# A reordered prologue and a Newton tail in a fused attention and expert layer

## The edit

- The logits' eight columns join the value projection: tiles of 128 + 8 columns, in six groups, each group in a bank of its own. VectorE adds the logit bias group by group.
- The projections of K and Q are ordered singly; the last four of the eight stand between the first tiles of hidden rows. Bank tables and waits follow.
- The transposed selection is copied by one ScalarE instruction for all four chunks, from four partition quadrants. The mask pattern exists in four quadrants.
- The mean weights reach the hidden rows by one matmul instead of four, from two small patterns. Sums, means, spread and fold move to later tiles.
- GpSimd adds the output bias to x after the parts, not before them.
- Twenty matmuls on constants run at the start of TensorE's program; their result is not used.
- The last four units take the rough reciprocal of ScalarE and a Newton step in two VectorE instructions. The heads that VectorE multiplies there change from 11, 10, 11, 10 to 5, 4, 11, 11. The last unit's sum over heads is made by 16 matmuls, without GpSimd.

```diff
+SHARED = HT - 1
+WARM = 20
...
-            return (11, 10, 11, 10)[u - LAST_EXACT] if u >= LAST_EXACT else H
+            return (5, 4, 11, 11)[u - LAST_EXACT] if u >= LAST_EXACT else H
...
+        VL_TILES = ((0, 3), (3, 6), (6, 8), (8, 11), (11, 14), (14, 16))
+        VL_BANK = (4, 5, 6, 3, 0, 1)
...
-        SUMS, MEANS, SPREAD, FOLD = 7, 7, 9, 12
+        SUMS, MEANS, SPREAD, FOLD = 9, 9, 12, 14
...
 # ScalarE
-            first_parts(0)
+            first_part(0)
+            first_part(1)
             transposed(2)
             transposed(3)
-            second_part(0)
-            second_part(1)
-            act.wait_ge(s_lb, 1)
+            first_part(2)
+            act.wait_ge(s_lb, len(VL_TILES))
             act.activation(rt[:, 1], rt[:, 0], ACT.Exp, scale=-1.0).then_inc(s_le, 1)
-            for c in range(1, 4):
-                first_parts(c)
+            first_part(3)
...
+                if n < 2:
+                    first_part(4 + n)
+                if n == 2:
+                    second_part(0)
+                    second_part(1)
+                    first_part(6)
                     act.wait_ge(s_selT, 1)
-                    for cc in range(4):
-                        selection(cc)
+                    act.copy(selT[:, :], bank[SELT]).then_inc(s_selc, 1)
...
 # VectorE
-            scatter_values(0)
-            scatter_values(1)
-            dve.wait_ge(s_lg, 1)
+            for g in range(3):
+                logits(g)
+                scatter_values(g)
+            for g in range(3, 6):
+                logits(g)
+            for g in range(3, 6):
+                scatter_values(g)
...
             def last_reciprocals(u):
-                dve.wait_ge(s_zc, u + 2)
+                dve.wait_ge(s_rr, u + 2)
+                dve.wait_ge(s_r, LAST_EXACT // 2)
+                link(dve.tensor_tensor(newton[:, :], pair_of(neg_z, u), pair_of(r0, u), ALU.mult))
                 dve.wait_ge(s_rc, u - 2)
-                dve.reciprocal(pair_of(rr, u), pair_of(neg_z, u)).then_inc(s_rl, 1)
+                dve.scalar_tensor_tensor(pair_of(rr, u), newton[:, :], 2.0, pair_of(r0, u), ALU.add, ALU.mult
+                                         ).then_inc(s_rl, 1)
...
 # TensorE
-            pe.wait_ge(s_const, 1)
+            pe.wait_ge(s_const, 2)
+            for _ in range(WARM):
+                pe.matmul(ps_z[:, :], neg_ident[:, :], neg_ident[:, :].unsqueeze(1).broadcast_to([P, 4, P]),
+                          start=True, stop=True, skip_group_check=True)
...
+            def project_vl(g):
+                for t in range(*VL_TILES[g]):
+                    ins = pe.matmul(values_and_logits(g)[:, t - VL_TILES[g][0], :], xnT[:, P * t:P * t + P],
+                                    w_sb[:, C_V:C_V + D + E], start=True, stop=True)
                 ins.then_inc(s_vp, 1)
...
             transposes(0)
             transposes(1)
             pe.wait_ge(s_wa, 32)
+            pe.wait_ge(s_xnT, 1)
             project_qk(0)
-            logits(0)
-            logits(1)
-            project_v(0)
-            project_v(1)
+            project_qk(1)
+            pe.wait_ge(s_xnT, 2)
+            for g in range(3):
+                project_vl(g)
+            project_qk(2)
+            pe.wait_ge(s_qkf, 1)
+            project_qk(3)
             transposes(2)
             transposes(3)
-            logits(2)
-            logits(3).then_inc(s_lg, 1)
-            for c in range(1, 4):
-                project_qk(c)
-            project_v(2)
-            project_v(3)
+            pe.wait_ge(s_xnT, 3)
+            pe.wait_ge(s_qkf, 2)
+            project_vl(3)
+            pe.wait_ge(s_xnT, 4)
+            project_vl(4)
+            project_vl(5)
...
+                if n == 1:
+                    pe.wait_ge(s_qkf, 4)
+                    project_qk(4)
+                    pe.wait_ge(s_vs, 16)
+                    project_qk(5)
+                if n == 2:
+                    pe.wait_ge(s_silu, 2)
+                    project_qk(6)
+                    pe.wait_ge(s_qkf, 5)
+                    project_qk(7)
...
                 if n == SPREAD:
                     pe.wait_ge(s_mw, 1)
-                    for i in range(SHARED):
-                        ins = pe.matmul(bank[SMALL][:, 8 + i:9 + i],
-                                        sel_pat[:, :, :].rearrange("e b c -> e (b c)")[:, P * i:P * i + P],
-                                        wm[:, 2:3], start=True, stop=True)
-                    ins.then_inc(s_wh, 1)
+                    pe.wait_ge(s_half, SHARED)
+                    pe.matmul(bank[SMALL][:, 8:8 + SHARED], half_pat[:, :, :].rearrange("e b c -> e (b c)"),
+                              wm_pairs[:, :], start=True, stop=True).then_inc(s_wh, 1)
...
             for u in range(UNITS - CTX_LAG, UNITS):
-                if u == LAST + 1:
-                    pe.wait_ge(s_zc, UNITS - 1)
-                    z_sum(UNITS - 1, BODY - 1)
+                if u == UNITS - CTX_LAG:
+                    last_z_sum()
```

More of the change, by code:

```diff
@@ L94, in layer_kernel @@
         wm = sb("wm", [E, 4])
-        sel_pat = sb("sel_pat", [E, E, I])
-        far_pat = sb("far_pat", [E, E, I], BF16)
-        selT = sb("selT", [E, S], BF16)
+        pair_pat = sb("pair_pat", [E, SHARED])
+        half_pat = sb("half_pat", [E, 2, I])
+        wm_pairs = sb("wm_pairs", [E, SHARED])
+        far_pat = sb("far_pat", [P, E, I], BF16)
+        selT = sb("selT", [P, 512], BF16)
         weight_of = sb("weight_of", [P, HT - 1])
@@ L106, in layer_kernel @@
         v_st = sb("v_st", [P, 2, H, 32])
+        silu_first = v_st[:, :, :, :].rearrange("p b h c -> p b (h c)")
         k_st = sb("k_st", [ROWS, 2, H, P], BF16)
@@ L125, in layer_kernel, with silu_of @@
         hid_late = ex[:, 6:8, :].rearrange("p c (t n) -> p c t n", n=512)
+        def silu_of(n):
+            return silu_first[:, n, :] if n < 2 else silu[:, n % 2, :]
         def hid_of(c, p):
@@ L146, in layer_kernel @@
         s_cst = sem("constants_begun")
+        s_far = sem("far_pattern_quadrants")
+        s_pat = sem("pair_pattern")
+        s_half = sem("half_pattern")
         s_vz = sem("v_pad_zeroed")
@@ L164, in layer_kernel @@
         s_vs = sem("v_scattered")
-        s_lg = sem("logits_ready")
         s_lb = sem("biased_logits_ready")
@@ L213, in layer_kernel @@
         s_out = sem("output_written")
-        CONSTS = 7 + E
+        CONSTS = 5 + E
         def wait(eng, s, value):
@@ L262, in last_out_of @@
             return ps_s[:, 3 + half, 0:2 * D]
+        last_z = ps_s[:, 3, 0:P]
         def heads_of_vector(u):
-            return (11, 10, 11, 10)[u - LAST_EXACT] if u >= LAST_EXACT else H
+            return (5, 4, 11, 11)[u - LAST_EXACT] if u >= LAST_EXACT else H
         def exact(u):
@@ L281, in pair_of, with values_and_logits @@
             return t[:, (k // 2) % 2].rearrange("p k n -> p (k n)")
[L284 to L287, removed]
-        DOWN_BANK, DOWN_ORDER = 7, (2, 3, 0, 1)
-        SHARED = HT - 1
-        TILES = [(c, SHARED) for c in range(4)] + [(c, p) for c in range(4) for p in range(SHARED)]
-        SUMS, MEANS, SPREAD, FOLD = 7, 7, 9, 12
+        QK_BANK = {(0, 0): 2, (0, 1): 3, (1, 0): 7, (1, 1): 2, (2, 0): 2, (2, 1): 3, (3, 0): 6, (3, 1): 2}
+        VL_TILES = ((0, 3), (3, 6), (6, 8), (8, 11), (11, 14), (14, 16))
+        VL_BANK = (4, 5, 6, 3, 0, 1)
+        SELT, SMALL = 3, 6
+        GATE_BANK = [4, 6, 0, 4, 3, 0] + [(2, 3, 0)[n % 3] for n in range(6, 20)]
+        UP_BANK = [5, 7, 1, 5, 2, 1] + [(5, 4, 1)[n % 3] for n in range(6, 20)]
+        DOWN_BANK, DOWN_ORDER = 7, (2, 3, 0, 1)
+        TILES = [(c, SHARED) for c in range(4)] + [(c, p) for c in (0, 1, 3, 2) for p in range(SHARED)]
+        SUMS, MEANS, SPREAD, FOLD = 9, 9, 12, 14
+        def values_and_logits(g):
+            n = VL_TILES[g][1] - VL_TILES[g][0]
+            return bank[VL_BANK[g]][:, 0:n * (D + E)].rearrange("p (t c) -> p t c", c=D + E)
         def exists(u, low=0):
@@ L369, in stage_v @@
             def stage_v(kt, i2):
+                sp.wait_ge(s_g2, 2)
                 sp.dma_start(v_st[:, i2].rearrange("p h c -> p (h c)"),
@@ L397, in store @@
                 sp.dma_start(dst, o_sb[:, :, :]).then_inc(s_out, 16)
-            sp.wait_ge(s_vs, 16)
+            sp.wait_ge(s_vs, 4 * len(VL_TILES))
             sp.wait_ge(s_wk[0], 16 * PARTS)
@@ L427, in _ @@
             pool.memset(neg_ident[:, :], 0.0).then_inc(s_cst, 1)
-            pool.memset(sel_pat[:, :, :], 0.0).then_inc(s_cst, 1)
+            pool.memset(pair_pat[:, :], 0.0).then_inc(s_cst, 1)
+            pool.memset(half_pat[:, :, :], 0.0).then_inc(s_cst, 1)
             pool.memset(far_pat[:, :, :], 0.0).then_inc(s_cst, 1)
-            pool.wait_ge(s_cst, 4)
+            pool.wait_ge(s_cst, 5)
             pool.affine_select(out=ident[:, :], in_=ident[:, :], compare_op=ALU.not_equal, fill=1.0,
@@ L435, in _ @@
                                ).then_inc(s_const, 1)
[L437 to L442, removed]
```

(161 more changed lines are left out.)

1 line of the change is left out of this document (removed).

## The computation

```python
xn = (x - mean) / sqrt(var + eps)
# attention, 16 heads of 8 features
Q, K, V = (heads(xn @ W.T + b) for W, b in ((Wq, bq), (Wk, bk), (Wv, bv)))
attn = softmax(einsum('bhqd,bhkd->bhqk', Q, K) / sqrt(8), axis=1)
y = einsum('bhqk,bhkd->bhqd', attn, V).merge_heads() @ Wo.T + bo
# 8 experts of 64 hidden rows, 2 chosen for each token
s = sigmoid(xn @ gate_w.T + lb_bias)
topw, topi = top_k(s, 2); topw = topw / (topw.sum(-1) + 1e-8)
for e in range(8):
    m = topi == e
    wmean = (topw * m).sum() / max(m.sum(), 1)
    f += where(m.any(-1), mlp_e(xn) * wmean, 0)
f += shared_mlp(xn)              # silu(xn @ G.T) * (xn @ U.T) @ D.T, 128 hidden rows
return x + y + f
```

## Where the time went without the edit

| what | before |
|---|---|
| time, median of 3 runs (lowest to highest) | 1241.6 us (1239.8 to 1241.73) |
| profiled execution: its own time / its span | 1239.52 us / 1237.7 us |
| busy share: PE, DVE, POOL, ACT | 98%, 95%, 92%, 70% |
| first transpose, first score matmul (chain of waits) | 10.59 us, 74.90 us |
| first eight and next eight transpose instructions (timeline) | 2.05 us, 1.07 us |
| last product of VectorE ends (chain of waits) | 1232.05 us |

### One profiled run, no edit

How to read it: one execution, slowest core, us unless ns; L and a number is a source line. 1 busy time by engine, 2 the same in 40 slices (tenths; PEclk the granted TensorE clock), 3 DMA queues, 4 the chain that set the end, 5 groups by cost and what they waited for, 6 DMA issues and landing times.

```text
span 1237.7 us, 38896 instructions
## 1 busy us (share of the span) xinstructions
PE 1211.8 (98%) x15776; PEld 786.0 (64%) x15776; DVE 1180.5 (95%) x648; ACT 864.8 (70%) x1975; POOL 1144.8 (92%) x809
## 2 busy tenths in 40 slices
PE   6999999999999999999999999999999999999997
PEld 4367666666666666666666666666666666666665
DVE  8446999999999999999999999999999999999998
ACT  5535777777777677777777677777777777777773
POOL 5427999999999999999999999999999999999997
PEclk9999999999999999999999999999999999999999
DMA  2510001000110100000011100110011100000000
GB/s 79 124 45 28 29 28 36 36 27 28 36 68 35 38 36 32 25 33 36 34 51 44 47 30 25 36 36 31 23 52 60 37 29 36 36 29 25 36 28 19
DMA packets 32995, 47.73 MB, mean 39 GB/s; under 512 B 14384, under 2 KB 18608, under 8 KB 32944
## 3 DMA queue, kind: packets, MB, share of 16 engines
q1 hardware_dynamic: 32512, 46.60, 11.0%
q10 hardware_dynamic: 432, 0.40, 0.1%
HBM read 26.03 MB, written 4.19 MB: 24 GB/s over the span
## 4 chain that ended last, share of the span: by engine, by line
PE 93%; DVE 5%; ACT 2%; issue 1%; ACTq 0%; DVEq 0%
PE context_bank L1069 25%; PE scores L1011 22%; PE normalizers L1081 22%; PE scores L1041 17%; DVE mx L821 2%; PE scores L981 2%; PE context_bank L955 1%; PE scores L971 1%; DVE ex L829 1%; DVE ex L837 1%; PE scores L911 1%; ACT ex L644 0%; PE scores L976 0%; ACT ex L647 0%; PE context_bank L927 0%
## 5 line engine op out<-in xcount | busy, mean ns | idle before, releaser
L507 POOL TENSOR_TENSOR xnT<-ex 128x1024 f32<-128x1024 f32 x256 | 618.7, 2417 | 49.6 <-ACT ex L650 49.5
L821 DVE TENSOR_REDUCE mx<-scores 128x128 bf16<-128x2048 f32 x256 | 584.6, 2284 | 16.0 <-PE scores L1011 15.8
L829 DVE TENSOR_TENSOR ex<-ex,normalizers 128x2048 f32<-128x2048 f32 x250 | 569.2, 2277 | 2.7 <-ACT normalizers L613 2.5
L1069 PE MATMUL context_bank<-ex,v_st 128*32 128x128 f32 x8192 | 378.0, 281 | 4.4 <-DVE ex L837 3.9
L512 POOL TENSOR_TENSOR w_sb<-xnT 128x512 f32<-128x512 f32 x256 | 327.5, 1279 | 20.1
L1011 PE MATMUL scores<-q_st,k_st 72*128 72x128 bf16 x4096 | 326.3, 221 | 3.6 <-ACT ex L644 2.5
L1011 PEld LDWEIGHTS scores<-q_st,k_st 72*128 72x128 bf16 x4096 | 231.5, 98 | 115.0 <-issue 88.7
L1081 PE MATMUL normalizers<-w_sb,ident 128*128 128x128 f32 x2048 | 295.2, 287 | 1.4 <-POOL w_sb L512 0.7
L1069 PEld LDWEIGHTS context_bank<-ex,v_st 128*32 128x32 f32 x8192 | 178.3, 108 | 165.6 <-issue 108.4
L1081 PEld LDWEIGHTS normalizers<-w_sb,ident 128*128 128x128 f32 x2048 | 247.8, 191 | 56.2 <-issue 34.8
L1041 PE MATMUL scores<-mx,neg_ident 128*128 128x512 bf16 x1024 | 264.0, 380 | 1.6 <-DVE mx L821 1.6
(11 more groups left out here) (119 smaller groups left out, 296.5 us busy)
## 6 DMA issues: line engine op xcount, KB each, us to landing
k_st<-k_parts SPq DMA_DIRECT2D x64, 288.0 KB
v_st<-v_pad SPq DMA_DIRECT2D x64, 256.0 KB, 2.4
q_st<-q_parts SPq DMA_DIRECT2D x48, 96.0 KB
k_parts<-ex SPq DMA_DIRECT2D x12, 128.0 KB, 2.3
q_parts<-ex SPq DMA_DIRECT2D x12, 128.0 KB, 2.4
x_sb<-x SPq DMA_DIRECT2D x4, 256.0 KB, 5.1
out<-hid SPq DMA_DIRECT2D x3, 256.0 KB, 2.6
w_sb<-w SPq DMA_DIRECT2D x1, 640.0 KB, 3.7
```

What stands on the lines that cost most here:

```text
L507: pool.tensor_tensor(sum2[:, j % 2, :], e[:, 0:1024], e[:, 1024:2048], ALU.add).then_inc(s_pair, 1)
L821: dve.tensor_reduce(mx[:, par, :], all_heads(par), AX.X, ALU.max).then_inc(s_m, 1)
L829: dve.tensor_tensor(e, e, r, ALU.mult).then_inc(s_p, 1)
L1069: ins = pe.matmul(ps_c[32 * jj:32 * jj + 32, P * s:P * s + P], v_st[:, (k // QS) % 2, h, :], ex[:, k % EBUF, P * h:P * h + P], start=False ...
```

## A guess before measuring

The prediction took TensorE to bound the prologue and VectorE the tail, where GpSimd would bind after the change, with the loop unchanged: 1241.6 - 5.4 - 2.4 = 1233.8 us, range 1230.5 to 1238.0.

## On the chip

Run time went down by 0.96%.

The kernel after takes 1228.76 us (1228.65 to 1228.81, four runs), the kernel before 1240.78 us (1239.8 to 1241.73, four runs): ratio 0.9904, 95% interval 0.9892 to 0.9916. The profiled executions took 1239.52 us (span 1237.7) and 1228.65 us (span 1226.7).

| part of the span | before | after | difference |
|---|---|---|---|
| start to first maximum (prologue) | 75.83 us | 68.81 us | -7.02 us |
| first to last maximum (loop) | 1138.27 us | 1135.86 us | -2.41 us |
| last maximum to end (tail) | 23.60 us | 22.03 us | -1.57 us |

A forecast was written before the change was run, and what follows sets the result against it.

The forecast's parts named there:

- the starting point: Time of the kernel before from which the forecast subtracted its prologue and tail gains: 1241.6 us.
- The loop between them is left as it is, so a shift of its start should reach the end whole.: Loop between prologue and tail: claimed unchanged, so an earlier start would shorten the whole time equally; no gain of its own.
- The prologue, forecast at -5.4 us: Stretch up to the first score matmul, set by TensorE: savings less an allowance for waits, -5.4 us in sum.
- Merging the logits into the value matmuls: Prologue: separate logit matmuls (1.68 + 1.95 us) go, riding as eight more columns on the values; about -3.4 us.
- The early rate of TensorE: Prologue: matmuls on constants put first bring early transposes and projections to the later, higher rate; about -1.8 us.
- The spread: Prologue: spread of the mean weights goes from 0.98 us to one matmul; -0.7 us.
- new waits: Prologue: 0.5 us set against the gain, for x's second half being normalized and the selection copy queued on ScalarE.
- The tail, forecast at -2.4 us: Stretch after the last maximum, set by VectorE before: end moves from 1232.05 to near 1229.5 us, -2.4 us.
- Two VectorE instructions of 0.42 us for a reciprocal of 1.66 us: Tail: each exact reciprocal becomes two operations of the last addition's size; -0.8 us, twice.
- GpSimd would then be what the end waits for: Tail: GpSimd, given eleven heads net, needs about 10.1 us for 33 heads, ends near 1229.5 us and binds.
- The forecast's strongest way to a slower kernel: TensorE waits 0.9 us at each of ten shared-bank waits and GpSimd delays the last units: about 1244 us; slower 0.04.

## Afterwards

### Why the time fell further than forecast

The forecast was 1233.8 us with a range of 1230.5 to 1238.0; the kernel took 1228.76 us, against 1240.78 before. The main cause of the gain is the prologue, which TensorE binds from 18.23 us on: VectorE's first maximum of the loop began at 68.81 us instead of 75.83, and the largest part of that, 3.41 us, comes from logits that ride on the value matmuls. The next cause is one that the forecast ruled out, the loop: 1135.86 instead of 1138.27 us. The time lies 5.04 us below the forecast. The loop makes 2.41 us of that, the prologue beyond its forecast 1.62 us, and the starting point 2.08 us, for the forecast subtracted from a median of 1241.6 us what it read in an execution of 1239.52 us; the tail brought 0.83 us less than forecast. These sum to 5.28 us.

**"The loop between them is left as it is, so a shift of its start should reach the end whole."** This is the step that failed, in its first half: the shift did reach the end, but the loop was not left as it is. Its instructions are the same, but smaller constants moved the tiles behind them by 4544 bytes per partition. With that, GpSimd's pair sum, its addition of one half of the heads' exponentials to the other (128x1024), went from 2417 to 2358 ns. Before, GpSimd's work for a unit was about as long as the unit (4.40 us), so its lag behind ScalarE's exponential grew over the first 30 units of each block of 64 to about 0.6 us, and from then on single units took 4.5 instead of 4.4 us (4.42 us on average). With the change and the tiles put back at their old addresses the kernel took 1231.72 us, which the range would have held; with the old kernel and its tiles moved to the new addresses the loop alone fell to 1135.86 us and the time to 1238.03 us. Both show that the addresses make the loop's 2.4 us. Which of the moved tiles does it, and why GpSimd is faster at one address than at the other, was not found. It is not shown for every chip either: on a second chip the kernel before, at its old addresses, took 1237.29 us with spans from 1235.3 us, 2.4 us less than the 1237.7 us of the profiled execution, and no profile of it was taken there. The kernels close to the one after kept their span of 1226.5 to 1226.8 us on that chip, so the gain there is some 8.5 us (1228.75 against 1237.29 us, with the weight sums back at their old tile). The page of the kernel before could have given a warning: GpSimd was busy for 92% of the span, which left it little room in a loop whose limit the forecast did not look for.

**The prologue, forecast at -5.4 us, measured at -7.02.** The terms that were named are right. Merging the logits into the value matmuls was put at 3.4 us; with the logits as matmuls of their own the first maximum came 3.41 us later. The early rate of TensorE was put at 1.8 us; without the twenty constant matmuls the first maximum came 1.64 us later. The spread, 0.7 us, went from 0.98 to 0.31. Mis-sized were the waits. Of the 0.5 us put down for new waits the timeline shows 0.37 us, TensorE's pause for VectorE's normalization between the first transposes, and that is already inside the 1.64 us; and two old waits that went were not counted. One is TensorE's wait for the sums of the experts' weights behind tile 7 of the hidden rows, in the chain of waits of the kernel before from 36 us on:

```profile
44.54 1.07 PE scores L981 x2
...
45.80 0.37 DVE route_sums L804
46.17 0.30 DVE route_sums L806
...
46.51 0.25 PE normalizers L996 x4
```

From 45.61 to 46.51 us TensorE had nothing to do, 0.90 us. The move of the sums to tile 9 is not what took this away: with them back at tile 7 the span stayed at 1226.7 us, and VectorE began the routing operations at 32.1 instead of 39.2 us. Which part of the new order brings that is not shown. The other is the first transpose, 0.45 us earlier (10.14 instead of 10.59 us): VectorE's addition to the variances took 0.56 us before and 0.17 us after, now that GpSimd's memset of the padded values ends at 5.98 instead of 7.94 us, ahead of it. The five terms, 3.41 + 1.64 + 0.67 + 0.90 + 0.45 = 7.07 us, come close to the whole of 7.02. That they fit so well is in part luck: without the constant matmuls the first transpose also came 0.18 us later, so the 1.64 and the 0.45 share up to that much.

**The tail, forecast at -2.4 us, measured at -1.57.** Two VectorE instructions of 0.42 us for a reciprocal of 1.66 us came as forecast, for the first pair. The failed part is that GpSimd would then be what the end waits for: GpSimd's last product ended 0.5 us before VectorE's. The second Newton step was late for two reasons that the forecast left out. It needs the sum over heads of the last unit, which is now 32 matmul instructions (3.8 us) on TensorE, and its rough reciprocal was done only at 1215.57 us. Then its product took 1.36 instead of 0.42 us: it began inside GpSimd's product and ended 0.3 us after it. With GpSimd's share cut so that it ended earlier, that product took 0.42 us, but the span fell by 0.2 us only, for VectorE had more heads to multiply.

The Trainium skill, "SBUF — State Buffer", section "Who interferes with whom", says that a VectorE instruction with two SBUF inputs contends with a GpSimd instruction that reads SBUF, and that the port pair the two engines share is an exclusive lock, where the order of issue decides which of them waits. The 1.36 us here, and the 0.42 us with GpSimd idle, agree.

The forecast's strongest way to a slower kernel, 0.9 us at each of ten new waits, did not come: before 18.23 us TensorE's timeline shows pauses of 0.37 and 0.24 us, and from there the chain of waits shows TensorE alone up to the first score matmul.

### What to carry to other kernels

When a diff changes a tile's size, look at what is allocated behind it: a loop whose code is untouched can change its time, and a kernel padded back to the old addresses tells that share from the rest. Before a loop is called unchanged, look for the engine that is busy for nearly the whole of a unit, and for a lag that grows over many units. For an operation moved to VectorE beside a long GpSimd product, ask whether both its operands lie in SBUF: its price is then the rest of GpSimd's instruction.

### What the runs showed of the hardware

- GpSimd's addition of two SBUF halves went with the tiles' addresses: 2416 and 2417 ns at the old ones, 2358 and 2360 ns with the exponentials and their neighbours 4544 bytes per partition lower, in two kernels each; the tile it writes had not moved.
- Short VectorE operations with two SBUF operands ended with GpSimd's operation of the moment. In the kernel before, VectorE's and GpSimd's timelines from 36 us:

```profile
39.20 1.01 DVE L794 SCALAR_TENSOR_TENSOR rs<-rs 128x16 f32<-128x16 f32 x1
40.25 0.25 DVE L795 RECIPROCAL rs<-rs 128x16 f32<-128x16 f32 x1
40.54 0.79 DVE L796 TENSOR_TENSOR rs<-rs 128x16 f32<-128x16 f32 x1
41.36 1.07 DVE L797 TENSOR_TENSOR rs<-rs 128x16 f32<-128x16 f32 x1
```

```profile
37.91 6.77 POOL L464 TENSOR_TENSOR ex<-ex 128x512 bf16<-128x512 f32 x6
```

  GpSimd's six operations, one behind the other, end at 40.19, 41.30 and 42.41 us among others; the three with two operands end at 40.21, 41.33 and 42.43, and the reciprocal with one takes 0.25 us between them.
- TensorE began at the lower of its two levels in every kernel. The weights of the constant matmuls of 512 columns were loaded 0.43 us apart up to 7.23 us, which is 1.2 columns per ns, and 0.22 us apart from 7.52 us on, 2.4 per ns; from 2.56 us up to then TensorE had worked without a pause. The timeline of weight loads in the kernel after:

```profile
6.81 0.15 PEld L950 LDWEIGHTS normalizers<-neg_ident 128*128 128x128 bf16 x1 [0.28 <-issue]
7.23 1.68 PEld L950 LDWEIGHTS normalizers<-neg_ident 128*128 128x128 bf16 x8 [0.28 <-issue]
```

  The granted clock reads 1.00 over 0 to 10 us and does not show it. The Trainium skill, "TensorE: Matmul & The Clock Gate", section "Part 1: The HAM clock gate", says that the idle state runs at 1.2 GHz and that activity releases 2.4 GHz; the rows agree. The kernel after kept within 0.16 us over its four runs; without the constant matmuls they lay 1.2 us apart, but with them and the old addresses 2.1 us, so that the constants steady the time is not shown.
